# Cross attention on one core: band tiles spread over each half, near search pieces read by VectorE

**Trace summary.** One profiled execution on the slowest core, in us unless ns is written; L12 is line 12 of the kernel. 1 busy time (PEld: TensorE's weight loads), 2 busy tenths in 40 slices (PEclk: granted clock), 3 DMA queues, 4 the chain that ended last, 5 costly groups with the idle time before them and its releaser, 6 DMA issues. The chain is left out here.

```text
span 2091.3 us, 49202 instructions
## 1 busy us (share of the span) xinstructions
PE 1876.0 (90%) x18871; PEld 1173.9 (56%) x18934; DVE 1773.7 (85%) x2390; ACT 1760.1 (84%) x3459; POOL 285.7 (14%) x272
## 2 busy tenths in 40 slices
PE   3685999999989999999989999999989999999986
PEld 2451556555656655565656565555656565665663
DVE  7775889898988889898989888898989898888975
ACT  1366989898989999898989899998989899999961
POOL 4430011111110001111111101011111111000111
PEclk9998999999999999999999999999999999999998
DMA  6373001010112101010113000010112010010000
GB/s 210 111 217 123 29 5 33 7 33 7 33 30 77 36 2 34 5 33 7 33 42 93 7 7 32 3 34 5 33 56 80 7 33 7 7 33 2 5 3 34
DMA packets 49051, 82.93 MB, mean 40 GB/s; under 512 B 6848, under 2 KB 28608, under 8 KB 48816
## 3 DMA queue, kind: packets, MB, share of 16 engines
q1 hardware_dynamic: 48816, 79.78, 12.3%
HBM read 61.17 MB, written 18.59 MB: 38 GB/s over the span
## 5 line engine op out<-in xcount | busy, mean ns | idle before, releaser
L1032 ACT ACTIVATE prob<-s_ps 128x512 f32<-128x512 f32 x1632 | 1073.0, 663 | 142.9 <-DVE s_ps L1124 98.2
L1135 DVE TENSOR_TENSOR prob_lo<-prob 128x1024 bf16<-128x1024 f32 (+1 forms) x816 | 927.4, 1138 | 214.5 <-ACT prob L1032 196.6
L1019 ACT ACTIVATE seen<-a_ps 128x512 bf16<-128x512 f32 (+1 forms) x1536 | 971.5, 663 | 20.6 <-PE a_ps L924 12.8
L969 PE MATMUL o_ps<-values,prob 128*128 128x129 f16 x6528 | 748.8, 222 | 47.4 <-ACT o_sb L1038 34.3
L971 PE MATMUL o_ps<-values,prob_lo 128*128 128x65 f16 x6528 | 714.0, 194 | 0.0
L969 PEld LDWEIGHTS o_ps<-values,prob 128*128 128x128 bf16 x6528 | 602.5, 98 | 196.8 <-DVE prob_lo L1135 40.4
L971 PEld LDWEIGHTS o_ps<-values,prob_lo 128*128 128x128 bf16 x6528 | 588.1, 99 | 142.6 <-issue 4.3
L950 PE MATMUL s_ps<-q_hihi,k_hilo 128*128 128x512 f16 x1632 | 623.6, 382 | 24.8 <-ACT prob L1032 24.5
L951 PE MATMUL s_ps<-q_low,k_high 128*128 128x512 f16 x1632 | 622.2, 381 | 0.0
L924 PE MATMUL a_ps<-k_seek,q_seek 128*128 128x512 f16 (+1 forms) x1664 | 552.6, 376 | 54.7 <-ACT q_low L1022 27.2
L1075 DVE TENSOR_TENSOR best<-best,seen 128x1024 bf16<-128x1024 bf16 (+1 forms) x768 | 517.3, 674 | 16.9 <-ACT seen L1019 11.7
(11 more groups left out here) (122 smaller groups left out, 627.4 us busy)
## 6 DMA issues: line engine op xcount, KB each, us to landing
table<-bias_scr SPq DMA_DIRECT2D x16, 896.0 KB, 6.5
table_b<-bias_b_scr SPq DMA_DIRECT2D x16, 448.0 KB, 4.5
v_scr<-vst SPq DMA_DIRECT2D x13, 516.0 KB, 5.0
values<-v_scr SPq DMA_DIRECT2D x24, 258.0 KB, 2.7
k_scr<-parts SPq DMA_DIRECT2D x12, 512.0 KB, 3.7
k_hilo<-k_scr SPq DMA_DIRECT2D x48, 128.0 KB, 3.0
q_scr<-parts SPq DMA_DIRECT2D x8, 512.0 KB, 3.6
q_hihi<-q_scr SPq DMA_DIRECT2D x64, 64.0 KB, 2.3
```

What stands on the lines that cost most here:

```text
L969: pe.matmul(acc, prob_hi[:, buf(h, s), rows, 1], values[:, t, :], start=(t == 0 and r % 2 == 0), stop=False, skip_group_check=True)
L1019: act.activation(to, a_ps[:, bank(u, i), 0:w], ACT.Copy).then_inc(s_copy, 1)
L1032: act.activation(prob[:, buf(h, s), :], s_ps[:, s % S_BUFS, :], ACT.Exp, scale=1.0 / SCALE).then_inc(s_exp, 1)
L1135: dve.tensor_tensor(prob_lo[:, bufs, :], prob[:, bufs, :], prob_hi[:, bufs, :, 1], ALU.subtract).then_inc(s_lo, 1)
```

**Starting point.**

| | before |
|---|---|
| median of 3 runs | 2091.46 us (2088.53 to 2095.53) |
| the profiled execution: time, span | 2093.28 us, 2091.3 us |
| busy: TensorE, VectorE, ScalarE, POOL | 1876.0, 1773.7, 1760.1, 285.7 us |
| granted TensorE clock, mean of the span | 0.977 |
| `prob_lo` on VectorE (L1135) | 816 instructions, mean 1138 ns |
| joins of two search pieces on VectorE (L1075) | 768, mean 674 ns |
| search copies on ScalarE (L1019) | 1536 and 128, mean 663 and 614 ns |
| TensorE groups: L969, L971, L950, L951, L924, L930 | 748.8, 714.0, 623.6, 622.2, 552.6, 79.2 us |

**Computes.**

```python
x = x + attn(layernorm(x), ctx)       # x 1024x128, ctx 6404x128
...
scores = einsum('bhqd,bhkd->bhqk', Q, K) * D ** -0.5   # 16 heads, D = 64
rel = clip(abs(arange(1024)[:, None] - arange(6404)[None, :]), 0, 383)
scores = scores + rel_pos_bias[:, rel][None]           # constant where |q - k| >= 383
attn = softmax(where(mask, scores, -1e9), axis=-1)
out = einsum('bhqk,bhkd->bhqd', attn, V)
...
x = x + tanh(((layernorm(x) @ W0) @ W1) @ W2 + bias)
```

**Patch.**

- The order of key tiles in a half is no longer 0 to 50. Band tiles lie at fixed places (`BAND_PLACES`), as neighbouring pairs some 8 to 10 steps apart. Keys and values are loaded and reloaded in the order that follows.
- Two or three steps before each such pair lies a step whose low part POOL makes; there are again 9 of them a head.
- The search goes through far pieces by columns of four row blocks, and its near pieces stand at fixed steps (`NEAR_JS`). TensorE no longer adds the bias to near pieces, and the bf16 table, its conversion and its load are gone. ScalarE no longer copies near pieces: VectorE reads them from PSUM with the f32 table, adds and takes their maximum in one instruction (`take_near`), into `near_top`.
- The rest of the pieces is joined as before, two at a time where they go together: 40 joins a head in place of 48.
- VectorE does the band addition and the near piece of a slot before its low parts. TensorE no longer takes two steps together in part of the head.

```diff
-PIECE_ORDER = [(FIRST_PIECE + c) % PIECES for c in range(PIECES)]
-LOAD_ORDER = list(dict.fromkeys(c // 2 for c in PIECE_ORDER))
-ORDER = [(pair * 2 + b, c) for pair in range(BLOCKS // 2) for c in PIECE_ORDER for b in range(2)]
-NEAR = [[i for i, (r, c) in enumerate(ORDER) if near_piece(u, r, c)] for u in range(HALVES)]
-JOINS = BLOCKS // 2 * (PIECES - 1)
+BAND_PLACES = ((4, 5, 12, 13, 20, 21, 28, 29, 36, 37), (5, 6, 15, 16, 25, 26, 35))
+BAND_TURN = (BAND[0].index(LOAD_TILES), 0)
+def tiles_of(u):
+    near = iter(BAND[u][BAND_TURN[u]:] + BAND[u][:BAND_TURN[u]])
+    last = BAND[u][-1]
+    far = iter([t for t in [*range(last, TILES), *range(last)] if t not in BAND[u]])
+    places = BAND_PLACES[u][:len(BAND[u])]
+    return [next(near) if place in places else next(far) for place in range(TILES)]
+TILE_AT = [tiles_of(u) for u in range(HALVES)]
+assert all(sorted(tiles) == list(range(TILES)) for tiles in TILE_AT)
+IN_BAND = [[t in BAND[u] for t in TILE_AT[u]] for u in range(HALVES)]
...
+NEAR_JS = ((4, 7, 10, 16, 21, 26, 31, 36, 41, 46), (15, 19, 23, 27, 31, 35, 39))
+DOUBLE_J = 25
+def seek_order(u):
+    far = [(r, c) for c in [*range(FIRST_PIECE, PIECES), *range(FIRST_PIECE)] for r in range(BLOCKS)
+           if not near_piece(u, r, c)]
+    odd = [(r, c) for r, c in far if (r ^ 1, c) not in far]
+    far = [piece for piece in far if piece not in odd]
+    far = far[:BLOCKS] + odd + far[BLOCKS:]
+    near = [(r, c) for c in range(FIRST_PIECE) for r in range(BLOCKS) if near_piece(u, r, c)]
+    order, at = [], {}
+    for j in range(TILES):
+        for _ in range(2 if j == DOUBLE_J else 1):
+            at.setdefault(j, []).append(len(order))
+            order.append((near if j in NEAR_JS[u] else far).pop(0))
+    assert not near and not far
+    return order, at
+SEEK = [seek_order(u) for u in range(HALVES)]
+ORDER = [order for order, _ in SEEK]
+SEEK_AT = [at for _, at in SEEK]
+FAR = [[i for i, (r, c) in enumerate(ORDER[u]) if not near_piece(u, r, c)] for u in range(HALVES)]
+NEAR = [[i for i, (r, c) in enumerate(ORDER[u]) if near_piece(u, r, c)] for u in range(HALVES)]
...
+def joined(u):
+    far, joins = FAR[u][BLOCKS:], []
+    while far:
+        n = 2 if len(far) > 1 and ORDER[u][far[0]][0] < ORDER[u][far[1]][0] and piece_width(
+            ORDER[u][far[0]][1]) == piece_width(ORDER[u][far[1]][1]) else 1
+        joins.append(far[:n])
+        far = far[n:]
+    return joins
+JOINED = [joined(u) for u in range(HALVES)]
+JOINS_PER_HEAD = sum(map(len, JOINED))
...
-BAND_SLOTS = (range(SHIFT - LAG, SHIFT - LAG + 7), range(SHIFT - LAG + 1, SHIFT - LAG + 11))
-BAND_PACE = 0.3
-def seek_steps(quiet):
-    pace = [BAND_PACE if j in quiet else 1.0 for j in range(TILES)]
-    steps = {}
-    for i in range(SEEKS):
-        step = next(j for j in range(TILES) if sum(pace[:j + 1]) > i * sum(pace) / SEEKS)
-        steps.setdefault(step, []).append(i)
-    return steps
-SEEK_AT = [seek_steps(quiet) for quiet in BAND_SLOTS]
+NEAR_LAG = 0
...
-POOL_STEPS = [0, 2, 4, 6, 8, 50, 52, 54, 56]
+BAND_STEPS = [u * TILES + place for u in range(HALVES) for place in range(TILES) if IN_BAND[u][place]]
+POOL_AT = {s: (s - 2) // 2 * 2 for s in BAND_STEPS[::2] if s >= 2}
+POOL_STEPS = list(POOL_AT.values())
...
+LOW_AT, POOL_AFTER = {}, {}
 for _f, _n in LOW:
     if _f not in POOL_STEPS:
-        _in_band = _n == 1 and any(_f in steps for steps in BAND_AT.values())
-        _at = min((x for x in BAND_AT if x > _f + 1), default=_f + 1) if _in_band else _f + _n
-        LOW_AT.setdefault(min(_at, _f + 3), []).append(_f)
-for _s in POOL_STEPS:
-    POOL_AFTER[_s] = max((f for f in LOW_DVE if f < _s), default=None)
+        LOW_AT.setdefault(_f + _n, []).append(_f)
+for _s, _f in POOL_AT.items():
+    POOL_AFTER[_f] = max((f for f, n in LOW if f not in POOL_STEPS and f + n < _s), default=None)
...
-                    near = i in NEAR[u]
-                    a_out = a_ps[:, bank(u, i), 0:w]
-                    mm = pe.matmul(a_out, q_seek[:, u, r * P:(r + 1) * P], k_seek[:, c * PIECE:c * PIECE + w],
-                                   start=True, stop=not near)
-                    if near:
-                        if i == NEAR[0][0] and u == 0:
-                            pe.wait_ge(s_tab_b, (h + 1) * 16)
-                        first = c * PIECE + u * UNIT + r * P
-                        mm = pe.matmul(a_out, ident_h[:, :], table_b[:, h % 2, first:first + w], start=False, stop=True)
-                    mm.then_inc(s_seek, 1)
+                    pe.matmul(a_ps[:, bank(u, i), 0:w], q_seek[:, u, r * P:(r + 1) * P],
+                              k_seek[:, c * PIECE:c * PIECE + w], start=True, stop=True).then_inc(s_seek, 1)
...
-            def slots(h, both, more, groups, next_groups):
-                for s in both:
-                    h2, s2 = ahead(h, s)
-                    if s + LAG < STEPS or more:
-                        u, t = half_of(s2)
-                        if u == 0 and t % LOAD_TILES == 0:
-                            pe.wait_ge(s_k[t // LOAD_TILES], (groups if s + LAG < STEPS else next_groups) * 48)
-                        scores(h2, s2)
-                for s in both:
-                    for h2, u, j in searched(h, s, more):
-                        seek(h2, u, j, next_groups, more or j < ROW_STEP)
-                for s in both:
-                    products(h, s, groups)
-            pe.wait_ge(s_set, 6)
+            def slot(h, s, more):
+                groups = h // REP + 1
+                if s + LAG < STEPS or more:
+                    scores(*ahead(h, s), groups if s + LAG < STEPS else (h + 1) // REP + 1)
+                for h2, u, j in searched(h, s, more):
+                    seek(h2, u, j, h2 // REP + 1, more or j < ROW_STEP)
+                products(h, s, groups)
...
+                    if i in NEAR[u]:
+                        continue
+                    r, c = ORDER[u][i]
...
+            def take_near(h, u, i):
+                r, c = ORDER[u][i]
+                place = h * NEAR_PER_HEAD + u * len(NEAR[0]) + NEAR[u].index(i)
+                if i == NEAR[0][0] and u == 0:
+                    dve.wait_ge(s_tab, (h + 1) * 16)
+                after(dve, s_near, place - 1)
+                dve.wait_ge(s_seek, unit(h, u) * SEEKS + i + 1)
+                dve.tensor_tensor_reduce(near_sum[:, place % 2, :], a_ps[:, bank(u, i), :],
+                                         bias_of(h, c * PIECE + u * UNIT + r * P, PIECE), 1.0, LEAST, ALU.add, ALU.max,
+                                         near_top[:, u, r, c:c + 1]).then_inc(s_near, 1)
...
+                    dve.wait_ge(s_near, h * NEAR_PER_HEAD + (u * len(NEAR[0])) + len(NEAR[u]))
                     dve.wait_ge(s_after, n + FOLDS + 1)
-                    dve.tensor_scalar(top[:, 1, :], top[:, 0, :], -PEN, None, ALU.max).then_inc(s_after, 1)
+                    dve.tensor_reduce(top[:, 0, :], near_top[:, u, :, :], AX.X, ALU.max).then_inc(s_after, 1)
...
             def slot(h, s, more):
-                if s + LAG < STEPS or more:
-                    front(*ahead(h, s))
+                within = s + LAG < STEPS or more
+                if within:
+                    near_bias(*ahead(h, s))
+                for search in searched(h, s, more):
+                    seek_near(*search)
+                if within:
+                    h2, x = ahead(h, s)
+                    if x == 0:
+                        low_parts(h2 - 1, STEPS)
+                    low_parts(h2, x)
                 elif s + LAG == STEPS:
                     low_parts(h, STEPS)
                 for search in searched(h, s, more):
-                    seek(*search)
+                    seek_far(*search)
```

More of the change, by code:

```diff
@@ L83 @@
 assert STEPS % S_BUFS == 0 and STEPS % 2 == 0 and P_BUFS % 2 == 0
[L84 removed]
+LEAST = -3.0e38
 LAG = 6
@@ new lines @@
+KEYS_USED = [max(place for place, t in enumerate(TILE_AT[1]) if t // LOAD_TILES == c) + 1 for c in range(LOADS)]
+KEYS_ORDER = sorted(range(LOADS), key=KEYS_USED.__getitem__)
+KEYS_FIRST = {min(place for place, t in enumerate(TILE_AT[0]) if t // LOAD_TILES == c): c for c in range(LOADS)}
+NEAR_JS = ((4, 7, 10, 16, 21, 26, 31, 36, 41, 46), (15, 19, 23, 27, 31, 35, 39))
[14 more added lines that the diff above has]
+    return order, at
@@ L111 @@
+JOINED = [joined(u) for u in range(HALVES)]
+JOINS_PER_HEAD = sum(map(len, JOINED))
+assert all([ORDER[u][i] for i in FAR[u][:BLOCKS]] == [(r, FIRST_PIECE) for r in range(BLOCKS)] for u in range(HALVES))
+LOAD_ORDER = list(dict.fromkeys(c // 2 for _, c in ORDER[0]))
+LOAD_USED = {l: max(i for i, (_, c) in enumerate(ORDER[1]) if c // 2 == l) + 1 for l in LOAD_ORDER}
+RELOAD_ORDER = sorted(LOAD_ORDER, key=LOAD_USED.__getitem__)
 TABLE = max([t * P + u * UNIT + UNIT for u in range(HALVES) for t in BAND[u]]
-            + [ORDER[i][1] * PIECE + ORDER[i][0] * P + u * UNIT + PIECE for u in range(HALVES) for i in NEAR[u]])
```

(134 more changed lines are left out.)

74 lines of the change are left out of this document (30 added, 44 removed).

**Forecast.** VectorE in the band and TensorE outside it limit by turns; afterwards VectorE's 106.5 us plus 4 to 5 us of waits gives about 111.5 us a head, 3.8 less, times 15 or 16: 2033 us, 1988 to 2082 in 8 of 10 cases.

**Effect.** Change in run time: -2.5%.

The changed kernel takes 2041.15 us (median, 2039.08 to 2041.89) beside 2092.35 us before in the same comparison: ratio 0.9754, 95% interval 0.9736 to 0.9773, 51 us off. The profiled execution has a span of 2039.6 us, granted clock 0.984 in the mean.

A forecast was written before the change was run, and what follows sets the result against it.

The forecast's parts named there:

- Two limits take turns, VectorE in the band, TensorE outside it: Kernel before: outside the band TensorE is busy 6.00 us of 6; in the band VectorE is full, TensorE 4.61 and 3.78.
- 17 matmuls fewer are worth 3.6 us a head on the path: TensorE, outside the band: 17 bias matmuls a head removed, each worth about 0.21 us after overlap, 3.6 us a head.
- VectorE becomes the engine with most to do, about 106.5 us a head: VectorE, now 100.0 us a head, takes 17 additions from PSUM and drops 8 joins, coming to about 106.5 us.
- The forecast had TensorE at 98 us: TensorE's 1149 matmuls a head take 101.4 us at its full slice's pace, some 98 us without the 17.
- the 6.4 that the prices add up to: VectorE, per head: 17 additions from PSUM at 0.71 us cost 12.0 us; 8 joins fewer at 0.70 give back 5.6.
- Spread pairs bring the gain, for VectorE's work is then hidden under all steps: Whole head: spread pairs hide VectorE's 106.5 us under all 102 steps, where its work was bunched while TensorE idled.
- The way to the other side, where VectorE's order holds a bank and stops TensorE and ScalarE: At 34 places, waits behind 1.2 us low parts: 0.25 us more each, 8 us a head, about 2150 us; slower 0.14.

**Why the prediction was nearly right in its time and half wrong in its reasons.**

For the measured outcome, 2092.35 to 2041.15 us, one edit suffices, and the change contains it: the search for the row maximum runs at one piece a step nearly all through. The kernel before slowed it to 0.3 in the slots of the band, with 5 of 104 pieces a head in 17 slots (counted from the code), and doubled it up in others. Setting that pace to 1.0 in the kernel before, and nothing else, gave 2040.85 us, 51.6 us off (ratio 0.9753, interval 0.9735 to 0.977, beside 0.9754 for the whole change). The slowed search left TensorE idle where the band holds it up and added pieces where it was already busy 6.00 us of 6; 12 pieces a head move into those slots. In 12 us around the turn, where a head goes from its first half to its second, the search had 5 matmuls before and 10 with the even pace.

What is shown is that this edit suffices, and not that the changed kernel owes it its whole gain: the changed kernel with the uneven pace was not run. With the even pace, but the band together and the near pieces on TensorE and ScalarE, the changed kernel took 2063.41 us, 22.6 us more than the one edit gave. What else of the change costs that is open (the search's order by columns, the steps of POOL, VectorE's order of work, the band's places one or two steps later); taking steps singly on TensorE is not it, for alone it made no difference (2089.64 us). The gains of single edits in the kernel before also overlap: 36.2 us without the bias matmuls, 32 us with the sums copied earlier and 51.6 us with the even pace are together over twice the 51 us of the change.

The low clock went with it. In the kernel before TensorE waited 2.2 us at each turn for ScalarE to copy out the sums of the first half, and behind nine of 15 such waits it ran for between 3 and 4 us at a granted clock of 0.50; over the attention, with two such falls elsewhere, that lost 18.8 us of full speed, after the change 1.7 us. Taking only that wait out (ScalarE copies the sums one slot earlier) gave 2060.02 us, 32 us off: the wait and the clock together. How much each of the two is worth, and how much of the even pace's 51.6 us is the clock, stays open; 18.8 us, all that TensorE lost to it in that trace, is my estimate of the most. It does not set the time by itself: without the bias matmuls the kernel before lost 24.0 us to the clock and was 36.2 us faster. The Trainium skill, in "TensorE: Matmul & The Clock Gate", Part 1, says that the gate follows how busy the engine has been; the traces agree in the main: at the same turn the clock fell behind nine of 15 waits of 2.2 us, and in the kernel with the even pace, where the waits are 1.8 us and the search is denser around them, behind none. They don't show what decides: six waits of 2.2 us at the same place had no fall behind them.

Point by point:

- **Two limits take turns, VectorE in the band, TensorE outside it.** Right, and it held the answer. I read the uneven load as a matter of where the band tiles lie, and did not ask where the search's pieces lie. They were in the diff.
- **17 matmuls fewer are worth 3.6 us a head on the path.** In the kernel before their removal alone gave 36.2 us, 2.3 us a head. In the changed kernel 17 idle matmuls put back cost 8.7 us, 0.5 us a head, for TensorE then waited less for ScalarE's copies (114.6 to 64.3 us of 1200, its weight loads for the search). As busy time the price was right: TensorE's is 108.3 us a head before (1127.18 of 1200 times 115.3) and 104.8 after. As time on the path it was too high, most of all in the changed kernel.
- **VectorE becomes the engine with most to do, about 106.5 us a head.** VectorE's load was foreseen within about 2 us, but it is not alone: 1121.72 of 1200 us, times 111.7 us, is 104.4 us a head, level with TensorE's 104.8. The forecast had TensorE at 98 us, from the count of matmuls at the pace of one full slice; the same count gave 101.4 us for the kernel before, where 108.3 are measured. VectorE rose by 3.2 us a head (1053.35 of 1200 times 115.3 is 101.2) and not by the 6.4 that the prices add up to: its groups of instructions together do rise, from 107.6 to 114.5 us a head, but they overlap more, which the forecast allowed for on TensorE and not on VectorE. The near piece cost 0.77 us and not 0.71, since the instruction is followed by an 82 ns one that writes out the maximum. The Trainium skill, in "VectorE: DVE Perf Modes", "Two Vector instructions with no wait between them", says that an operation that also writes out its accumulator is two instructions; the trace agrees.
- **Spread pairs bring the gain, for VectorE's work is then hidden under all steps.** This is the step that came out wrong. With the near pieces on VectorE, the band together gave 2015.45 us beside 2041.15 us spread: spreading costs 25.7 us. With the near pieces on TensorE it gains 11 us (2063.41 to 2051.95). VectorE's load did become even, and its busy share rose from 87.8% to 93.5%. But ScalarE waited 151.7 us of 1200 for band additions beside 98.3 us with the band together, and its search copies stand behind the exponential that waits: TensorE's weight loads for the search waited 114.6 us for them beside 67.0 us. That these waits are the reason is read from the traces and not shown by a run: with the near pieces on TensorE spreading makes them longer too (59.1 to 82.5 us, and 48.1 to 76.2 us), and there the kernel gains, perhaps because there it also ends a longer wait at the turn (1.8 us a head beside 1.2).
- **The way to the other side, where VectorE's order holds a bank and stops TensorE and ScalarE.** In part, and smaller than was feared: spreading took back about 26 us and not over 100. The near pieces hold TensorE up little, its waits for VectorE to be done with one are 13.5 us of 1200 on the weight loads and 3.3 us on the matmuls; the long waits are ScalarE's for the band.
- **8 us off in the total (2033 forecast).** The total came close by luck, because errors cancelled: the matmuls were priced too high on the path (3.6 us a head beside 0.5 to 2.3), spreading had the wrong sign, and the even search, with the clock, was missing. Even the time of a head fits, 111.7 us beside 111.5 forecast. With the band together and the near pieces on TensorE and ScalarE the rest of the change gave 28 us (2063.41 us); the near pieces on VectorE then gave 48 us (2015.45 us), and spreading took 26 us back. The best of these kernels is thus the changed one with the band together, 2015.45 us.

Beside the one-number edit, all the rest of the change adds up to nothing: 2040.85 and 2041.15 us.

**What to carry to other kernels.**

When one engine is short in a stretch, look at what was taken out of that stretch for its sake: background work that mainly needs the other engines may do better if it goes on there, for otherwise they idle now and are full later (here one number, the pace of the search, gave 51.6 us). Count such work by stretch before pricing instructions. And price a scheduling change with the other parts as they will be: spreading the band helped by 11 us or cost 26 us, depending only on which engine had the near pieces.

**What the runs showed of the hardware.**

Behind a wait of 2.2 us on TensorE, in 6 us of which it was busy 3.33, the granted clock fell from 1.00 to 0.50 for between 3 and 4 us; this came at nine of 15 such waits. Behind a wait of 1.8 us at the same place it did not fall in any head of the two kernels that had it. The length of the wait is not all that counts: at changes of the key group one kernel had three waits of 2.4 to 2.6 us with no fall behind them, while in another the clock fell behind one of three such waits. At the low clock 128x512 matmuls took 0.62 us where they otherwise take 0.38. The VectorE instruction that adds and takes a maximum from PSUM (128x512 f32) took 683 ns, less than the 748 ns of the band's addition that writes back to PSUM; with the 82 ns of the instruction that writes the maximum out it is 765 ns.
